# Attention first in the tick, a cost-weighted share of attention per tick, and the FFN activations loaded in pieces

**Trace summary.** One profiled execution on the slowest core, in us unless ns is written; L12 is line 12 of the kernel. 1 busy time (PEld: TensorE's weight loads), 2 busy tenths in 40 slices (PEclk: granted clock), 3 DMA queues, 4 the chain that ended last, 5 costly groups with the idle time before them and its releaser, 6 DMA issues.

```text
span 4840.7 us, 67473 instructions; the slowest of 8 cores (4825.2 to 4840.7 us)
## 1 busy us (share of the span) xinstructions
PE 3597.9 (74%) x25600; PEld 2365.6 (49%) x25600; DVE 1177.1 (24%) x2521; ACT 1051.8 (22%) x1378; POOL 38.7 (1%) x77
## 2 busy tenths in 40 slices
PE   2222299999999999999477777787787888878600
PEld 1222144444444445888455555555565556556500
DVE  6777111111111111111033222222222222222222
ACT  3333000000000000000023333444444444444300
POOL 0000000000000000000000000000000000000000
PEclk7555599999999999999788998999999999999855
DMA  3333523222232223222523323222222222232299
GB/s 139 139 139 122 182 53 66 53 59 59 53 65 53 54 65 73 55 54 55 184 78 98 92 83 90 86 73 84 85 83 86 80 89 78 80 89 62 85 311 341
DMA packets 305782, 468.93 MB, mean 97 GB/s; under 512 B 168128, under 2 KB 270528, under 8 KB 282816
## 3 DMA queue, kind: packets, MB, share of 16 engines
q1 hardware_dynamic: 295104, 363.96, 23.5%
q0 software_dynamic: 10368, 100.67, 10.1%
HBM read 363.88 MB, written 150.99 MB: 106 GB/s over the span
## 4 chain that ended last, share of the span: by engine, by line
PE 67%; DVE 11%; ACT 8%; issue 5%; DMA 5%; another core or an unknown queue 3%; DVEq 0%; ACTq 0%; SPq 0%
PE qk_ps L310 27%; PE f_ps L614 20%; PE v_ps L349 9%; ACT e L636 6%; PE pv_ps L599 5%; PE sc_ps L580 4%; DMA out<-p5o 4%; DVE at_st L678 2%; DVE stat L204 1%; ACT jnk_bf L166 1%; ACT jnk_bf L164 1%; DVE qf L215 1%; DVE xn_bf L201 1%; DVE par L660 1%
## 5 line engine op out<-in xcount | busy, mean ns | idle before, releaser
L310 PE MATMUL qk_ps<-xnT_sb,wqk 128*128 128x512 bf16 x6144 | 1329.0, 380 | 74.1 <-DMA bv_sb<-bv_rep 74.1
L636 ACT ACTIVATE e<-sc_ps,cpool 128x512 bf16<-128x512 f32 (+3 forms) x1280 | 869.6, 711 | 1280.6 <-PE sc_ps L580 688.6
L614 PE MATMUL f_ps<-wfb,xqT_sb 128*128 128x256 bf16 x8192 | 1003.5, 284 | 61.9 <-DMA xqT_sb<-s_xqT 61.9
L310 PEld LDWEIGHTS qk_ps<-xnT_sb,wqk 128*128 128x128 bf16 x6144 | 601.8, 98 | 801.1 <-issue 77.9
L614 PEld LDWEIGHTS f_ps<-wfb,xqT_sb 128*128 128x128 bf16 x8192 | 830.2, 102 | 223.3 <-issue 82.8
L599 PE MATMUL pv_ps<-v,e 128*128 128x129 bf16 x4352 | 487.2, 231 | 441.3 <-DVE at_st L678 252.5
L599 PEld LDWEIGHTS pv_ps<-v,e 128*128 128x128 bf16 x4352 | 319.4, 102 | 705.0 <-issue 669.2
L580 PE MATMUL sc_ps<-qt,kt 128*128 128x512 bf16 x1280 | 523.6, 413 | 13.6 <-ACT e L636 7.8
L653 DVE TENSOR_SCALAR y<-f_ps,mos_sb 128x256 f16<-128x256 f32 x256 | 123.9, 484 | 1489.0 <-PE f_ps L614 1489.0
L349 PE MATMUL v_ps<-wvb,xnT_sb 128*128 128x256 bf16 x4096 | 447.3, 273 | 1.1 <-DVE qks L324 1.1
L349 PEld LDWEIGHTS v_ps<-wvb,xnT_sb 128*128 128x128 bf16 x4096 | 400.7, 98 | 47.9 <-issue 1.6
(11 more groups left out here) (47 smaller groups left out, 927.3 us busy)
## 6 DMA issues: line engine op xcount, KB each, us to landing
x_t<-x SPq DMA_DIRECT2D x16, 2048.0 KB, 9.2
wqk<-wq POOLq DMA_DIRECT2D x32, 1024.0 KB, 11.1
wfb<-wf POOLq DMA_DIRECT2D x16, 2048.0 KB, 7.5
xs<-x SPq DMA_DIRECT2D x256, 128.0 KB, 2.4
s_par<-par SPq DMA_DIRECT2D x256, 128.0 KB, 2.2
p5p<-s_par SPq DMA_DIRECT2D x16, 2048.0 KB, 18.5
out<-p5o SPq DMA_DIRECT2D x16, 2048.0 KB, 25.4
s_xnT<-strip SPq DMA_DIRECT2D x16, 1024.0 KB, 3.8
```

Of the source, the lines that this page charges most:

```text
L310: ins = t.matmul(qk_ps[nt % 2][:, tc * 512:(tc + 1) * 512], wqk_blk[nt % 2][:, k, :], xnT_sb[:, 4 * tc:4 * (tc + 1), k, :], start=(k == 0) ...
L614: ins = t.matmul(f_ps[j % 2][:, 0:256], xqT_sb[:, tt, k, :], wf_blk[fb % 2][:, k, :], start=(k == 0), stop=(k == NK - 1))
L636: s.activation(e_sb[ei % 2][:, q0:512], sc_ps[ei % 2][:, q0:512], AF.Exp, bias=cpool[:, 1:2], scale=cpool[:, 0:1]).then_inc(sem["a4"], 1)
```

**Old kernel.**

| | us |
|---|---|
| median of 2 runs | 5093.68 |
| lowest and highest | 4846.98, 5340.38 |
| the profiled execution's own time | 4842.37 |
| its span (slowest core) | 4840.7 |
| TensorE matmul busy | 3597.9 (74%) |
| VectorE busy | 1177.1 (24%) |
| ScalarE busy | 1051.8 (22%) |

**Computes.**

```python
# per batch element: x (2048, 4096), 32 query heads, 16 KV heads, head size 128
xn = _layernorm(x, axis=-1)
# attention
q = xn @ Wq.T + bq;  k = xn @ Wk.T + bk;  v = xn @ Wv.T + bv
scores = einsum(q, k) * SCALE          # causal mask, softmax
attn = einsum(softmax(scores), v)
# FFN: one int8 matmul of 2048 x 4096 by 4096 x 4096
x_scales = max(abs(xn)) / 127.0        # per token
x_int8 = clip(round(xn / x_scales), -128, 127)
y = x_int8 @ w_int8.T                  # exact integers
ffn = (y * matmul_out_scale).astype(float16) * weight_scale * x_scales
out = x + attn + ffn
```

**Change tried.** The pieces of the attention list that fall to a tick are now cut by an estimate of their cost, no longer by their number; the first 24 ticks get an extra budget of one FFN tile's cost (3712) on top of the mean (about 3384). TensorE runs a tick's attention items ahead of its FFN tile, and VectorE its merges ahead of the FFN eviction. xqT_sb is loaded in 16 pieces of 1 MB, each waited for by the FFN tile that reads it first: eight on GpSimd's queue behind the first two weight blocks, eight on SyncE's. Loads of K, V and Q may be issued one tick earlier, and in a tick the attention stores come ahead of the loads.

```diff
-        win = [(NI * t // NJ, NI * (t + 1) // NJ) for t in range(NJ)]
+        def item_cost(kind, i):
+            c, g, hi, lt = work[i]
+            if kind == "sc":
+                return 236 + (116 if lt >= 4 * c else 0)
+            return 116 * (4 - max(0, lt - 4 * c))
+        costs = [item_cost(k, i) for k, i in pe_order]
+        P3_TICK = 32 * 116
+        FRONT = 24
+        total = sum(costs)
+        base = total / NJ
+        extra = P3_TICK
+        rem = total - min(total, FRONT * (base + extra))
+        win = []
+        idx = 0
+        for t in range(NJ):
+            budget = base + (extra if t < FRONT else 0)
+            a = idx
+            acc = 0.0
+            while idx < NI and (acc + costs[idx] <= budget or idx == a):
+                acc += costs[idx]
+                idx += 1
+            if t == NJ - 1:
+                idx = NI
+            win.append((a, idx))
...
             if hi == 0 and cg >= 2:
-                lt_ = max(lt_, int(tick_of_item[last_pv_item[2 * cg - 3]]) + 1)
+                lt_ = max(lt_, int(tick_of_item[last_pv_item[2 * cg - 3]]))
             if pi >= 2:
-                lt_ = max(lt_, int(tick_of_item[last_sc_item[pi - 2]]) + 1)
+                lt_ = max(lt_, int(tick_of_item[last_sc_item[pi - 2]]))
...
# GpSimd, after the weight block fb is issued
+                    if fb == 1:
+                        wait_all(g, ST1_DONE)
+                        for u in range(8):
+                            if u >= 1:
+                                g.wait_ge(sem["l3"], 16 * u)
+                            g.dma_start(out=xqT_sb[:, u, :, :],
+                                        in_=xqT3[:, u, :, :]).then_inc(sem["l3"], 16)
...
# SyncE
-                for q4 in range(4):
-                    sync.dma_start(out=xqT_sb[:, q4 * 4:(q4 + 1) * 4, :, :],
-                                   in_=xqT3[:, q4 * 4:(q4 + 1) * 4, :, :]).then_inc(sem["l3"], 16)
                 for t in range(NJ):
...
+                    if t < 8:
+                        if t >= 1:
+                            sync.wait_ge(sem["l3b"], 16 * t)
+                        sync.dma_start(out=xqT_sb[:, 8 + t, :, :],
+                                       in_=xqT3[:, 8 + t, :, :]).then_inc(sem["l3b"], 16)
+                    for pi in atst_at[t]:
+                        emit_at_store(sync, pi)
                     for pi in loads_at[t]:
                         emit_p4_loads(sync, pi)
-                    for pi in atst_at[t]:
-                        emit_at_store(sync, pi)
...
# TensorE
-                t.wait_ge(sem["l3"], L3_TOTAL)
                 t.wait_ge(sem["e2v"], NVB * NT)
                 for t_ in range(NJ):
                     fb, tt = t_ // NT, t_ % NT
                     j = t_
+                    a, b = win[t_]
+                    for idx in range(a, b):
+                        kind, i = pe_order[idx]
+                        if kind == "sc":
+                            emit_scores2(i)
+                        else:
+                            emit_pv(i)
+                    if j < 8:
+                        t.wait_ge(sem["l3"], 16 * (j + 1))
+                    elif j < 16:
+                        t.wait_ge(sem["l3b"], 16 * (j - 7))
                     t.wait_ge(sem["w3s%d" % (fb % 2)], 16 * (fb // 2 + 1))
...
                     ins.then_inc(sem["m3"], 1)
-                    a, b = win[t_]
-                    for idx in range(a, b):
...
# VectorE: the merges of a tick, unchanged in themselves, now stand ahead of
# v.wait_ge(sem["m3"], j + 1) and the FFN eviction
```

More of the change, by code:

```diff
@@ L74, in build_nc @@
                      "st2vs0", "st2vs1", "st2vs2", "st2vs3",
-                     "w3s0", "w3s1", "l3",
+                     "w3s0", "w3s1", "l3", "l3b",
                      "x3s0", "x3s1", "m3", "a3", "e3",
@@ L412, in build_nc @@
         NI = len(pe_order)
-        win = [(NI * t // NJ, NI * (t + 1) // NJ) for t in range(NJ)]
+        def item_cost(kind, i):
[22 more added lines that the diff above has]
+            win.append((a, idx))
+        assert win[-1][1] == NI
         tick_of_item = np.zeros(NI, dtype=int)
@@ L564, in _ @@
                                    in_=par_stage[jj % 2][:]).then_inc(sem["st3s%d" % (jj % 2)], 16)
-            L3_TOTAL = 4 * 16
             @block.tensor
@@ L649, in _ @@
                     j = t_
+                    for pi in mrg_at[t_]:
+                        c, g, hi = pairs[pi]
+                        ktl = 4 * (c + 1)
+                        v.wait_ge(sem["m4"], m4_pv[(c, g, hi, ktl - 1)])
+                        if pi >= 2:
+                            v.wait_ge(sem["at4s%d" % (pi % 2)], 16 * (pi // 2))
+                        for qv in range(4):
+                            v.reciprocal(rec4[:, qv:qv + 1],
+                                         pv_ps[qv][:, 128:129]).then_inc(sem["d4"], 1)
+                            d4c += 1
+                        v.wait_ge(sem["d4"], d4c)
+                        for qv in range(4):
+                            v.tensor_scalar(at_st[pi % 2][:, qv, :], pv_ps[qv][:, 0:128],
+                                            rec4[:, qv:qv + 1], None, ALU.mult).then_inc(sem["d4"], 1)
+                            d4c += 1
+                        assert d4c == d4_mrg[(c, g, hi)]
                     v.wait_ge(sem["m3"], j + 1)
@@ L665, in _ @@
                                     x_strip[j % 2][:], ALU.add).then_inc(sem["e3"], 1)
[L666 to L681, removed]
         AT4_DONE = [("at4s%d" % jj, 16 * 64) for jj in range(2)]
```

**Forecast.** TensorE was taken to set the pace in the attention and FFN tick loop. From 4842 us, 42 us off for the first wait and 28 us added for at_st stores gave 4828 us, range 4775 to 4885 us.

**Effect.** The edit cost 0.68% of the run time.

The change made the kernel slower by 0.7%: the ratio of its time to that of the kernel before is 1.0068, with an interval of 1.0055 to 1.0080. The medians are 4875.3 us and 4841.9 us, so the loss is about 33 us. The profiled execution took 4871.19 us, with a span of 4869.4 us.

A forecast was written before the change was run, and what follows sets the result against it.

The forecast's parts named there:

- first wait: TensorE's one wait for all of xqT_sb at the tick loop's start: 61.9 us falls to 20 us, 42 us won.
- The term for the stores: First query chunk: a tick's third merge waits for the first one's at_st store, 2.4 us each, about 28 us added.
- The merges stay as exposed as before: Tick loop: TensorE's 252.5 us in 100 merge waits unchanged; a boundary hides a merge about once in five.
- The strongest way to the other side: SyncE's queue blocks on loads ahead of stores and FFN strips: 154 us added, 4954 us; slower by over 2%: 0.06.

**Why the prediction was wrong.**

The prediction was 4828 us (4775 to 4885) from 4842, a small gain; the kernel lost 33 us, to 4875 us. The time lies in the range but moved the other way.

The main cause is the pair of buffers for the normalised output (at_st). A merge is the step in which VectorE normalises a finished head pair into one of them, and a store that frees it is issued only in the tick after its merge. The doubled ticks of the first query chunk end up to three pairs each, so the third merge of a tick waits for the first one's store, and TensorE waits for the merge. VectorE waited 75.6 us in 10 waits for stores, and TensorE's merge waits of that chunk rose from 58.6 to 89.1 us. With four buffers alone the changed kernel took 4830 us, a ratio of 0.9968 to the kernel before, instead of 1.0068.

The second cause is where the new cut puts its breaks, the places in the attention list where an FFN tile runs. With the buffers already at four, a cut by number with the same front loading took 0.9917 of the time before, the cost cut 0.9968: about 25 us.

By stretches of the loop (each less 3.5 us for every FFN tile in it), the 29 us between the two profiled executions are -38 for the first wait, +52 for the first chunk, -16 for the second and +31 for the last two.

- The first wait, predicted to fall from 61.9 to 20 us (-42), fell to 24.1 us (-37.8). With the old cut put back alone, the swap and the pieces took 4805 us, 40 us less than before. This step held.
- The term for the stores was right in mechanism and too small: 28 us predicted, from 2.4 us to landing in most of 12 ticks. The four buffers took 43 us off the merge waits of the first chunk and 48 us off its length (278.2 to 230.7 us). By the list 8 of the 12 ticks end three pairs. The 2.4 us were a median of stores that no large load ran beside. Here a store was issued behind the loads of its tick and a 1 MB piece, and landed in a median of 6.9 us in the first 120 us of the loop; the waits of TensorE were up to 12.6 us.
- "The merges stay as exposed as before", a term put at nothing, failed. It was reasoned as a chance, a break in the right gap once in five. Attention first in the tick did leave them alone (252.4 us with the old cut against 252.5), but the cost cut's breaks keep a fixed place relative to the pairs: in chunks 3 and 4 all 64 merges were waited for, 154.6 us against 128.5 us in 50 waits. With the cost cut alone, without front ticks and at a budget 5% larger, 52 waits took 113.0 us there.
- Left out of the sum: exponential waits of value items grew by 13.5 us, and in the first chunk the granted clock fell from 0.87 to 0.69, so that its score, mask and value matmuls took 102 us instead of 81 us. These did not decide the outcome: with even front loading and four buffers those matmuls took 101 us, and the kernel ran at 0.9917 of the time before. Left out on the other side was the second chunk, 16 us shorter: its merge waits fell from 65.4 to 45.4 us, with an FFN tile for VectorE to evict first in 7 of 25 waits instead of 18. All FFN tiles together took 960 us before and after.

The strongest way to the other side that the prediction named was SyncE's queue blocking on loads ahead of stores, two landings for each of the first 32 pairs, 154 us. The size was far off, as TensorE waited for a Q load only once, the 24.1 us, but part of the mechanism was there: in the longest wait the store went out 10 us after its merge, behind a Q load that SyncE issued at 2414.42.

Still open: how much of the store waits is late issue and how much slow landing, as no run changed one without the other. Open too is why cutting the rest of the list, behind the first 24 ticks, by number (8.8 items a tick), with fewer merges waited for, costs 7 to 11 us more than the changed cut. Its exponential waits are 16 to 22 us longer, but no run isolated them. That the length of a merge wait depends on an FFN eviction ahead of it is read from timelines; no run tested it.

**What to carry to other kernels.**

When work is packed more densely into steps, recount the buffers whose release is tied to the step: with two buffers and the release one step later, 70.4 of 75.6 us of VectorE's stalls came at the third use in a step. Where a long block of other work hides a short dependent stall, the place of the breaks has to be chosen, or at least counted in the list; equal cost per step can lock the breaks out of the one useful gap. Look too at what the block leaves in the queue of the engine that ends the stall: here a merge wait had a mean of 1.7 us alone and 2.9 us with an FFN eviction ahead of it. Price a DMA on a new critical path by its landing time beside the transfers that the change puts there, not by its quiet median.

**What was not expected of the hardware.**

A 128 KB store that landed in a median of 2.4 us in the kernel before took a median of 6.9 us, and up to 10.9 us, in the first 120 us of the changed loop, with 1 MB loads on both queues; with four buffers the median there was 10.9 us. In the first chunk from its first matmul the granted clock was 0.69, with TensorE busy for 61% of the time, instead of 0.87 with 73%; in the kernel before it was 0.53 in the wait for xqT and 0.83 in the 89 us right behind it.
